# Transformer block with three attentions on eight cores: first weights as four transfers of query and key chunks, scaled rows left in PSUM, feed-forward orders, and the last group's rows by unit

**Trace summary.** The page is one execution under the profiler, slowest core; times in us unless marked ns, Lnnn a source line. Parts: engine busy times, 40 slices in busy tenths (PEclk is TensorE's granted clock), DMA queues, the critical chain, the costliest instruction groups (busy, mean ns, idle before and its releaser), DMA issues.

```text
span 252.2 us, 8795 instructions; the slowest of 8 cores (250.7 to 252.2 us)
## 1 busy us (share of the span) xinstructions
PE 229.4 (91%) x3844; PEld 209.4 (83%) x3844; DVE 169.9 (67%) x343; ACT 145.7 (58%) x241; POOL 80.0 (32%) x86
## 2 busy tenths in 40 slices
PE   7298989989999999999999989898999899999960
PEld 7297979979999999999999979697887788887840
DVE  2378986986956857648677644875582557587875
ACT  2264688758668757567466594439256635744430
POOL 2020755465454341330531404070441113031241
PEclk9769999999999999999999999999999999999997
DMA  5902726006004000000000000000000000000010
GB/s 123 326 20 54 222 33 141 3 4 208 5 3 166 6 3 0 5 3 1 3 3 4 3 3 3 0 3 3 3 1 3 3 0 3 0 19 9 8 37 21
DMA packets 6040, 9.16 MB, mean 36 GB/s; under 512 B 1745, under 2 KB 3793, under 8 KB 6002
## 3 DMA queue, kind: packets, MB, share of 16 engines
q1 hardware_dynamic: 6002, 8.60, 11.9%
HBM read 8.07 MB, written 0.52 MB: 34 GB/s over the span
## 4 chain that ended last, share of the span: by engine, by line
PE 66%; DVE 13%; ACT 12%; issue 4%; DMA 2%; POOL 0%; SPq 0%; POOLq 0%; DVEq 0%; ACTq 0%
PE ps_ring L202 11%; PE ps_ring L620 11%; PE ps_ring L204 9%; PE ps_ring L203 9%; PE ps_o L593 6%; PE ps_ring L562 5%; PE ps_s L536 4%; PE ps_ring L496 3%; PE ps_s L551 3%; PE ps_o L606 3%; DMA raw_a<-in_wk 2%; ACT prob L745 2%; ACT L732 2%; DVE smax L933 2%; DVE xrow L843 2%
## 5 line engine op out<-in xcount | busy, mean ns | idle before, releaser
L1036 POOL TENSOR_TENSOR prob<-prob,ssum 128x1024 f32<-128x1024 f32 (+1 forms) x24 | 38.7, 1616 | 98.7 <-DVE ssum L945 98.7
L712 ACT ACTIVATE qk<-ps_ring 128x512 f32<-128x512 f32 (+1 forms) x68 | 40.1, 592 | 18.4 <-PE ps_ring L204 17.0
L933 DVE TENSOR_REDUCE smax<-ps_s 128x16 f32<-128x1024 f32 (+1 forms) x24 | 25.0, 1044 | 16.0 <-PE ps_s L536 10.8
L712 ACT ACTIVATE ot<-ps_o 128x1024 f32<-128x1024 f32 x16 | 16.3, 1021 | 29.4 <-PE ps_o L593 29.4
L712 ACT ACTIVATE vt<-ps_ring 128x512 f32<-128x512 f32 x48 | 27.8, 596 | 4.4 <-PE ps_ring L204 3.7
L943 DVE TENSOR_REDUCE ssum<-prob 128x16 f32<-128x1024 f32 (+1 forms) x24 | 24.7, 1029 | 4.3 <-ACT prob L745 4.2
L202 PE MATMUL ps_ring<-xt_hi,w_self_lo 128*128 128x256 f32 x64 | 20.2, 316 | 6.5 <-DVE xt_lo L812 6.4
L938 DVE TENSOR_TENSOR prob<-ps_s,smax 128x1024 f32<-128x1024 f32 (+1 forms) x24 | 25.1, 1047 | 0.8
L745 ACT ACTIVATE prob<-prob 128x1024 f32<-128x1024 f32 (+1 forms) x24 | 22.0, 917 | 3.7 <-DVE prob L938 3.4
L562 PE MATMUL ps_ring<-ident,prob 128*128 128x128 f32 x160 | 22.1, 275 | 1.7 <-ACT gate_t L732 1.1
L562 PEld LDWEIGHTS ps_ring<-ident,prob 128*128 128x128 f32 x160 | 17.8, 140 | 4.3 <-issue 3.3
(11 more groups left out here) (119 smaller groups left out, 577.5 us busy)
## 6 DMA issues: line engine op xcount, KB each, us to landing
raw_a<-in_wq SPq DMA_DIRECT2D x2, 256.0 KB, 4.6
raw_a<-in_wk SPq DMA_DIRECT2D x2, 256.0 KB, 5.7
raw_a<-in_wv SPq DMA_DIRECT2D x1, 512.0 KB, 6.4
wo_self<-in_wo SPq DMA_DIRECT2D x1, 512.0 KB, 8.4
raw_b<-in_wq SPq DMA_DIRECT2D x1, 512.0 KB, 6.8
wo_cross<-in_wo SPq DMA_DIRECT2D x1, 512.0 KB, 5.9
raw_a<-in_wq SPq DMA_DIRECT2D x1, 512.0 KB, 4.8
raw_b<-in_w_geglu SPq DMA_DIRECT2D x1, 512.0 KB, 4.5
```

What stands on the lines that cost most here:

```text
L712: return act.activation(dst, src, ACT.Copy)
L933: dve.tensor_reduce(top, ps, AX_X, ALU.max).then_inc(max_done, 1)
L1036: pool.tensor_tensor(p, p, ssum[:, u % 2, 0:a.heads].unsqueeze(2).to_broadcast([P, a.heads, SEQ]), ALU.mult).then_inc(prob_ready, 1)
```

**Old kernel.**

- time, median of 3 runs: 254.21 us (253.78 to 254.57)
- profiled execution, its own time: 254.23 us
- span of its slowest core (all: 250.7 to 252.2): 252.2 us
- TensorE matmul busy: 229.4 us (91%)
- VectorE, ScalarE, GpSimd busy: 169.9, 145.7, 80.0 us
- first two query transfers, 256 KB each, issue to landing: 4.6 us (median)
- norm_cols transfer, 3 KB, issue to landing: 5.4 us
- last products of the chain end, span ends: 245.53 us, 252.2 us

**Task.**

```python
# x: (128, 64, 128), ctx: (128, 64, 96); first block: 16 heads of 64; ln has scale and shift
x = attention(ln1(x), ln1(x), wq1, wk1, wv1, wo1) + bo1 + x       # self
x = attention(ln2(x), ctx,    wq2, wk2, wv2, wo2) + bo2 + x       # cross
h, gate = split(ln3(x) @ w_geglu.T + b_geglu)                     # 512 each
x = (h * gelu(gate)) @ w_ffout.T + b_ffout + x
# second block: 8 heads of 128, masked keys
y = softmax(mask((x @ Wq) @ (ctx @ Wk).T / sqrt(128))) @ (ctx @ Wv) @ Wo + x
out = (y - mean(y)) * rsqrt(var(y) + 1e-5) * gamma + beta
```

**Modification.** The first query and key weights are interleaved on the host, so that each of four transfers holds two query and two key chunks, each with a split of its own. A head is scaled in place in its PSUM bank, and split from there; the bank is released after the low part. In the feed-forward steps ScalarE's exponent moves ahead of some copies, gates wait in another order, and some query copies of the last attention change engine. The last head's low part moves in between the maximum and the subtraction of the softmax. At the end, the final rows of the earlier groups move one slot later, both turns of the last group are issued in one slot, the last unit's product goes to `ps_s`, and residual, statistics, normalisation and store of the last group are done by unit. The diff is cut to its core.

```diff
-    return (ready, 3), (ready + 1, 0)
...
-NORMS = range(END_NORM + NG)
+    return (ready, 3), (ready + 1, 0 if m < END_NORM else 1)
+
+
+
+NORMS = range(END_NORM + NG - 1)
+TAIL_NORMS = range(END_NORM + NG - 1, END_NORM + NG + 1)
...
+def turned(v, s):
+
+    u = 2 * v + s // 2
+    return [u - 1] + ([u] if (v, s) == (LAST_STEP, 2) else []) if u < UNITS else []
...
+    turn = [use for w in turned(v, s) for use in turns(w)]
     uses = [("gate", f, 0), ("gate", f, 1)] if p == 1 and f is not None else []
     if late(v):
         if p == 0 and attn(v + 1) is LAST:
             uses.append(("head", v + 1))
-        return uses + (value_uses(u) if p == 1 else []) + turns(u - 1)
-    return uses + fills(v, p)[0:2] + turns(u - 1) + FOLDS.get((v, s), [])
+        return uses + (value_uses(u) if p == 1 else []) + turn
+    return uses + fills(v, p)[0:2] + turn + FOLDS.get((v, s), [])
...
+SELF_SPLITS, QK_SPLITS = 6, 4
...
     if use[0] == "query":
-        return use[2] % 2 == 0 or (attn(use[1]).narrow and use[1] > 0)
+        if attn(use[1]) is LAST:
+
+            return use[2] == 0 or use[2] == 2 and ffn_group(use[1] - 1) is None
+        return use[2] % 2 == 0 or use[1] > 0
...
+        def last_bank(u):
+
+            return ps_s if u == UNITS - 1 else ps_o
...
         def self_split(n):
-            name, c = SELF_SPLITS[n]
-            at = PART[name] + 4 * c
-            return (w[:, at:at + 4, :] for w in (raw_self, *w_split["self"]))
+            return (w[:, 4 * n:4 * n + 4, :] for w in (raw_self, *w_split["self"]))
...
-            for c in range(2):
-                for name, at in (("wq1", 0), ("wk1", 8)):
-                    sp.dma_start(raw_self[:, at + 4 * c:at + 4 * c + 4, :], chunks(name, 4 * c, 4)).then_inc(self_loaded[c], 16)
-                if c == 0:
+            for n in range(QK_SPLITS):
+                at = slice(4 * n, 4 * n + 4)
+                sp.dma_start(raw_self[:, at, :], t["wqk1"].rearrange("p (k n) -> p k n", k=16)[:, at, :]).then_inc(self_loaded[n], 16)
+                if n == 0:
                     sp.dma_start(norm_cols[:, :], t["norm_cols"]).then_inc(cols_loaded, 16)
...
+            for m in (*NORMS[END_NORM:], *TAIL_NORMS):
+                g, tiles = norm_group(m), norm_tiles(m)
+                sp.wait_ge(rows_ready, m + 1)
+                sp.dma_start(orows[:, g * TPG + tiles[0]:g * TPG + tiles[-1] + 1, :], orow[:, g % 2, tiles[0]:tiles[-1] + 1, :])\
+                    .then_inc(out_sent[g % 2], 16)
...
                 if k == 0:
-                    head_split(("head", v))
-                if v == SELF.first and k in (0, 4):
-                    pe.wait_ge(self_low, 2 if k == 0 else 4)
+                    ring_read(pe, [("head", v)])
+                if v == SELF.first and k % 2 == 0:
+                    pe.wait_ge(self_low, k // 2 + 1)
...
-                        w, tall = [w[0:width, 8 * j + k, :] for w in w_split[a.name]], P
+                        w, tall = [w[0:width, 2 * k + j if a is SELF else 8 * j + k, :] for w in w_split[a.name]], P
...
+                if u == UNITS - 1:
+                    pe.wait_ge(shifted, UNITS)
...
-                            mm = pe.matmul(ps_o[64 * c:64 * c + 64, e * HALF + p * D:e * HALF + (p + 1) * D],
+                            mm = pe.matmul(last_bank(u)[64 * c:64 * c + 64, e * HALF + p * D:e * HALF + (p + 1) * D],
...
-                        for use in turns(u - 1):
-                            turn(use)
+                        for w in turned(v, s):
+                            for use in turns(w):
+                                turn(use)
...
             def high(use):
                 ps, (hi, _) = head_parts(use) if "head" in use[0] else fold_parts(use)[::2]
-                if "head" in use[0] and normed(use) is not None:
-                    ring_read(act, [use])
-                    copy(hi, turned[:]).then_inc(ring_high, 1)
-                    return
-                ring_filled(act, use)
+                if use in NORMED:
+                    act.wait_ge(scaled, NORMED[use] + 1)
+                else:
+                    ring_filled(act, use)
                 copy(hi, ps).then_inc(ring_high, 1)
...
                 _, f, i = use
+                ring_filled(act, use)
                 if i == 0 and f == 0:
                     act.wait_ge(ffn_loaded, 32)
                 if i == 0 and f > 0:
                     ring_read(act, [("up", f - 1, 0), ("up", f - 1, 1)])
-                ring_filled(act, use)
...
             def split_self(n):
-                act.wait_ge(self_loaded[n // 2], 32 if n < 4 else 16)
+                act.wait_ge(self_loaded[min(n, QK_SPLITS)], 16)
...
+
+                    gated = s >= 2 and f is not None and not late(v)
...
-                    for w in scored(v, s):
-                        exps(w)
-                    if (v, s) == (-1, 0):
+                        if use == ("value", u, 0) and gated and s == 3:
+                            exps(u)
+                    if not gated:
+                        for w in scored(v, s):
+                            exps(w)
+                    if (v, s) == (-2, 3):
                         split_self(2)
                         split_self(3)
                     if (v, s) == (-1, 1):
...
                 ring_filled(dve, use)
                 scale, shift = scale_shift(m)
-                dve.tensor_scalar(turned[:], ps, scale, shift, ALU.mult, ALU.add).then_inc(ring_release(use), 1)
-                dve.wait_ge(ring_release(use), RING[use] // BANKS + 1)
+                dve.tensor_scalar(ps, ps, scale, shift, ALU.mult, ALU.add).then_inc(scaled, 1)
                 dve.wait_ge(ring_high, HIGHS[use] + 1)
-                dve.tensor_tensor(lo, turned[:], hi, ALU.subtract).then_inc(low_done, 1)
+                dve.tensor_tensor(lo, ps, hi, ALU.subtract).then_inc(ring_release(use), 1)
...
-            def last_residual(v):
-                g = group(v)
-                dve.wait_ge(pv_done, pv_total(2 * v + 1))
+            def last_residual(v, tiles):
+
+                g, n = group(v), len(tiles)
+                dve.wait_ge(pv_done, pv_total(2 * v + tiles[-1]))
                 ring_read(dve, [("down", g)])
                 wait(dve, out_sent[g % 2], 16 * (g // 2))
+                at = tiles[0] * D
                 for c in range(2):
                     for e in range(2):
                         rows = slice(64 * e, 64 * e + 64)
-                        dst = flat(orow[rows, g % 2, :, :])
-                        ins = dve.tensor_tensor(dst, ps_o[64 * c:64 * c + 64, e * HALF:e * HALF + TPG * D],
-                                                dst if c else flat(x[rows, g * TPG:(g + 1) * TPG, :]), ALU.add)
+                        dst = flat(orow[rows, g % 2, tiles[0]:tiles[0] + n, :])
+                        ins = dve.tensor_tensor(dst, last_bank(2 * v + tiles[-1] if n < TPG else 2 * v)[64 * c:64 * c + 64, e * HALF + at:e * HALF + at + n * D],
+                                                dst if c else flat(x[rows, g * TPG + tiles[0]:g * TPG + tiles[0] + n, :]), ALU.add)
                         if c == 0:
                             ins.then_inc(half_added, 1)
                     if c == 0:
-                        dve.wait_ge(half_added, 2 * g + 2)
+                        dve.wait_ge(half_added, 2 * (g + 1 if n == TPG else NG + tiles[0]))
                 ins.then_inc(resid_done, 1)
...
-            def shift(u):
+            def shift(u, between=()):
                 a = unit_attn(u)
                 p, top, _ = heads_of(u, prob)
                 ps = ps_s[:, :] if a.narrow else ps_s[:, u % 2 * HALF:(u % 2 + 1) * HALF]
                 ps = ps.rearrange("p (q j) -> p q j", j=SEQ)
                 dve.wait_ge(scores_done, scores_total(u))
                 dve.tensor_reduce(top, ps, AX_X, ALU.max).then_inc(max_done, 1)
+                for use in between:
+                    low(use)
                 dve.wait_ge(max_done, u + 1)
                 if u >= 2:
...
+                        heads = [use for use in first_half(v, s) if use[0] == "head"]
                         for w in scored(v, s):
-                            shift(w)
+                            shift(w, heads)
                         for use in first_half(v, s):
                             if use[0] == "query" and not on_act(use):
                                 queries_out(dve, copy, use)
                             elif use[0] == "turn" and not on_act(use):
                                 turn_out(dve, copy, use)
-                            elif use[0] in SPLIT_USES:
+                            elif use[0] in ("fold_qk", "fold_last"):
                                 low(use)
                         if s == 2 and attn(v - 1) is LAST:
-                            last_residual(v - 1)
+                            if v <= LAST_STEP:
+                                last_residual(v - 1, range(TPG))
+                            else:
+
```

(103 more changed lines are left out.)

**Outcome.** Faster: a run takes 2.7% less time than it did.

The changed kernel took 247.75 us (median of four runs), against 254.22 us before. In one of the four, of 274.12 us, the cores of one die were granted a clock of 0.81 to 0.84; the ratio leaves it out, and the other three took 246.22 to 248.08 us, median 247.42. The ratio is 0.9726, 95% interval 0.9686 to 0.9766: about 7 us shorter. The profiled run took 247.42 us, its spans were 242.8 to 244.3 us.

The account below looks back on a forecast made before the run. TensorE was taken to bound the middle, chains of other engines the two ends. Savings 2 + 0.8 + 1.2 + 1.3 + 1.2 = 6.5 us, kept as 6.2 for overlap, gave 248.0 us, range 245.6 to 250.9.

Parts of the forecast that it names:

- the start: Kernel's beginning: one 256 KB transfer, there near 5.8 us, now suffices, so first projection near 9 us, 2 us earlier.
- the feed-forward orders: Feed-forward steps: TensorE idles some 4 us over 78 us; gate and copy orders should win back about 0.8 us.
- the end: Kernel's tail: savings of 1.2, 1.3 and 1.2 us on last sums, last turn and copy, and residual with statistics.
- a risk: Twelve heads: TensorE might wait while scaled rows hold their PSUM bank; 10 us lost, giving 258 us; chance of slower 0.05.
- The first term: Tail: centring and scaling of the group before the last, 0.61 us each, leave the path to last sums: 1.2 us.
- the second term: Tail: last turn and its copy overlap the previous unit's product, so the second product starts earlier: 1.3 us.
- The third term: Tail: residual of four 0.44 us operations has half the width for the last unit, with shorter statistics: about 1.2 us.

**Why the time was right and its parts were wrong.**

The forecast of 248.0 us met the measured 247.75 us by luck: its terms miss, and the misses cancel. It added 2 us for the start, 0.8 for the feed-forward orders and 3.7 for the end. In the profiled spans the start gave 0.1, the feed-forward steps 6.4, the end lost 0.6, and 1.8 came from the self steps, where the forecast saw only a risk. The main cause of the gain is the three orders in the feed-forward steps: with these alone put back the kernel took 253.0 us, and the stretch of those steps 78.98 us instead of 72.88 (79.24 before).

- **The feed-forward orders, forecast 0.8 us, measured 6.1 of the 6.4 over the stretch.** The step that failed gave the orders 0.8 of some 4 us of TensorE's idle time, without pricing a wait, and took idle time as the most there was to win. Over the stretch the idle time fell from 4.84 to 0.58 us, and the busy time of the same 1,106 products from 74.41 to 72.31 us as well (medians of the cores), so part of the waiting stood in busy time: with the order of the waits ahead of the gates put back, the waits that the profile names for the gates sum to 1.1 us, while the four steps lost 3.0. What costs is ScalarE's chain. Before, its 1.28 us table load ahead of the gates waited for the gate's product, 0.75, 0.77, 0.92 and 2.52 us in the four steps, and what stands behind it on ScalarE came later with it; with the product listed first among the waits, the load starts as soon as ScalarE is free, and runs beside the product. This order alone is worth 3.0 us in the stretch. The third query copy of the last attention stood behind the exponent and a second table load of 1.28 us; on VectorE it is off that chain, worth 2.1 us. The remaining 1.1 us of the three orders goes to the exponent's later place by difference, and 0.9 of it lies in the first step, where the kernels with all three orders and with only the gate order put back differ by that place alone. The other 0.3 of the 6.4 us stayed when the orders were put back; they may belong to the low parts of the last attention's heads, which moved ahead of the softmax's subtraction and were not run alone. The Trainium skill (ScalarE: Activation LUTs, What ACT_TABLE_LOAD costs) gives 1283 ns for the load, and the trace agrees with 1.28 us; it adds a drain of about 1380 ns, of which these rows show nothing, as the gate starts 0.02 us after the load (186.96 after 185.66 and 1.28).
- **The start, forecast 2 us, measured 0.1.** The step that failed was the time of the second transfer, which the forecast named but did not price. In the medians the four transfers landed at 5.95, 8.84, 9.52 and 10.17 us, against 4.59, 6.41, 7.67 and 9.15 us before. The first one, forecast for 5.8 us, landed at 4.4 to 4.6 us on four cores and at 7.3 to 8.2 us on the other four. On ScalarE the head (the first normalised and transposed rows) stood behind the split of the second, so the first projection began at 10.49 us, later than before (10.00). With the head ahead of that split it began at 9.14 us; the first scores then came at 18.82 us, while kernels with the start unchanged have them at 18.94 to 19.73, so a gain there is not shown. Why the transfers land later was not tried: beside the new layout, the 3 KB transfer of the scales and shifts now goes ahead of the second one, which is issued at 2.19 us instead of 1.72. Nor was the clock separated: TensorE's granted clock fell to 0.5 (1.2 GHz) around its wait for the first projection and stayed there for part of the start, on seven cores before and on all eight after.
- **The end, forecast 3.7 us, measured 0.6 lost.** The first term held: without the previous group's centring and scaling ahead of them, the last sums were done 4.60 us after the start of the last block of scores instead of 5.78, the 1.2 us of the forecast. The step that failed is the second term, 1.3 us for the overlap of the last turn: the copy of that turn was done 2.6 us earlier (7.33 us after the last scores instead of 9.92), but the last product started only 0.5 us earlier (9.50 instead of 9.97). The centring and scaling had left the path to the sums for the path to the previous group's residual, and TensorE waits 1.9 us for that residual ahead of the last group's products; the centring, now beside GpSimd's weighing, took 1.62 us instead of 0.60. The third term took half the width as half the time, and the first unit's own pass on VectorE as free. VectorE became the chain: two half-width passes of four operations at 0.30 us instead of one pass at 0.43. With the whole end put back VectorE finished 15.55 us after the last scores instead of 16.41, and the kernel took 246.91 us, no longer than with the changed end.
- **Scaled rows in PSUM, forecast as the risk, measured as a gain of 1.75 us, all of it in the self steps.** The forecast saw only that a bank is held longer; no wait came of it: in the changed kernel TensorE's list of waits is empty from 24 to 130 us. It missed that the subtraction of two SBUF tiles took up to 1.34 us while GpSimd worked, and a steady 0.43 with one operand in PSUM. With the SBUF tile put back, TensorE's two waits in the self steps, 1.6 us together, and the 1.75 us, came back (248.89 us). The Trainium skill (SBUF — State Buffer, SBUF: two separate sides) describes one port pair for which a VectorE operation with two SBUF inputs and GpSimd exclude each other; the trace agrees, 425 to 1410 ns from SBUF against 424 to 425 ns from PSUM.

**What to carry to other kernels.**

Follow the engine that feeds TensorE, not TensorE's idle share: a table load that waits for a product delays the copies behind it, and listing that wait so that the load can go first was worth 0.7 us a step here. A smaller first transfer brings the first use forward only if nothing ahead of it waits for the second one, and here the work behind the first use still waited for the second. Work moved off one wait can land on another: the rows that left the path to the last sums held up the residual that the last products wait for. Splitting a tail by unit pays only while the engine that does the elementwise work has slack: half the width cost 0.30 us against 0.43 here.

**What was not expected of the hardware.**

The order in which two kinds of waits are written ahead of an activation changes which of them holds the table load: with the product last the load waited 0.75 to 2.52 us before the change and 0.75 to 2.33 us with that order put back, with the product first it follows 0.02 us after the copy. The same subtraction takes 0.42 or up to 1.41 us, depending on whether its first operand lies in PSUM or in SBUF beside GpSimd work. Four transfers of 256 KB, issued from the same queue, landed up to 2.4 us later in the interleaved layout (second transfer 8.84 us against 6.41, of which 0.47 us is its later issue). In all seven kernels with this layout one core of each neighbouring pair (0 and 1, 2 and 3, 4 and 5, 6 and 7) had its first transfer at 4.4 to 5.8 us and the other at 6.8 to 8.4 us; before the change all eight had it at 4.2 to 5.6 us. Which of the two was early changed from kernel to kernel, and the cause stays open.
